# A decoder layer with two attentions and spline layers on eight cores: spline planes of one branch as a whole and a masked basis, weight differences on GpSimd, and changes in order around them

## The chip, the cores and the metric

One Trainium2 chip, eight cores. Each core computes one of eight sequences of the batch (256 tokens of 128 features) with the same program; nothing is exchanged. The time is the device time of the slowest core, in microseconds, as the median of several executions. A core's engines here are TensorE (PE, with its weight loads PEld), VectorE (DVE), ScalarE (ACT), GpSimd (POOL) and SyncE (SP, which issues all loads). Each has its own program, carried out strictly in order; they meet at semaphores.

## What is computed

Three residual blocks, each behind a layer norm:

```python
x = x + _L0_attn_ref(_layernorm(x), ...)                 # causal self-attention, 16 heads of 8
x = x + _L0_xattn_ref(_layernorm(x), ctx, ctx, mask, ...) # attention to ctx, with spline layers
x = x + _L0_ffn_ref(_layernorm(x), ...)                  # gated feed-forward, 384 wide
```

The second block makes queries, keys and values with one spline layer (`kan_linear`) over x and twice ctx, and ends in another:

```python
x = jnp.concatenate((q, k, v), axis=2)                   # q: normed x; k and v: ctx
base = jax.nn.silu(x2) @ base_w.T
bases = b_splines(x2, make_grid(in_f))                   # 8 cubic bases for each feature
sw = spline_w * spline_scaler[..., None]
spline = bases.reshape(x2.shape[0], -1) @ sw.reshape(sw.shape[0], -1).T
return base + spline
```

So for each feature there are nine "planes": eight spline bases and the silu. The 384 inputs are three pieces of 128; since k and v are both ctx, their weights can be summed.

## The kernel before

Everything is kept with features or tokens on 128 partitions. `NT` = 2 token tiles of 128 are worked on one behind the other. The order of the work on each engine is written out by hand, from line 684 (SP), 717 (GpSimd), 778 (ACT), 940 (TensorE) and in the VectorE block behind that; what matters for the time is which engine's program has what in front of what.

**Self-attention** runs in twelve units (one for each group of four heads in tile 0, two for each in tile 1). For a unit TensorE makes scores, VectorE the row maximum (L445), ACT the exponentials (L320), TensorE turns them (L333), and an eviction to `keys` follows on VectorE (L350) or, for the units in the tuple `(6, 10)`, on ACT (L356). `pe_values` multiplies with the values, `dve_divide` normalizes, `pe_flip` turns back and `project_out` (L973) projects.

**Spline planes.** Class `Splines`. A basis is symmetric, so it is made for knots k and k + 4 at once from a folded distance. ACT makes fold, distance, clip (or VectorE does) and squares; VectorE the cubes (L571, L572), the difference that is the basis (L582), and then four masked products for each pair of knots: basis times (x < knot) and basis times (x >= knot), L596. With `differences=True`, as the output's spline layer `out_kan` has it, the basis is written as a whole into plane k + 4 (L580) and only (x < knot) is made, into plane k (L592), and weights k hold the difference of weights k and k + 4. `order` is then `DIFFERENCE_STEPS`, otherwise `STEPS`. Each layer's ninth plane is silu, made as x (1 + tanh(x / 2)): ACT's tanh (L505), then a product and a sum on GpSimd (`pool_silu`, L538 and L540).

There are three: `ctx_kan`, `x_kan` (not `differences` before the change) and `out_kan`. All planes, weights and operands are float32.

**Spline weights.** `spl` holds the weights of pieces 0 (x), 1 and 2 (ctx) for the eight planes, `base` those of the silu. SP loads them in the order of L689 to L711. GpSimd scales and sums them, in order: for each of eight ctx planes a scaling of piece 1, one of piece 2 (L735) and their sum (L744), with the sum and scaling of `base` behind the fourth (L747, L749); the scalings of the eight x planes and of their `base` part (L735, L753); three of the output's weights (L757, L759); the silu of the ctx planes, the silu of the x planes; later the rest.

**TensorE around it.** `kan_qk` (L978) adds the queries' and keys' products of one plane after another, `kan_values` (L990) the values'. `i` counts the steps of the order, and the step with index 4 is the silu plane. Each step waits for its plane (`pe_wait`, L599) and its weight (`kan_w_ready`). Behind the self-attention come the ctx products, `norm2`, the first four steps of x for tile 0, the silu steps of ctx, then `kan_qk(x_kan, 0, 0, range(4, 9))`, which begins with the silu plane of x, tile 0, and the steps of tile 1; `rotate` (rope) and the cross-attention (`cross.pe_scores`, L298) follow, then `out_kan` and the feed-forward.

**Warm-up matmuls** (L177) multiply zeros to keep TensorE occupied.

Of the kernel before, what the change touches and what calls it, by code (L numbers as in the profile page):

```python
# [17 lines left out]
P = 128  # L18
# [80 lines left out]
def build(nc, a, out):  # L99
    with ExitStack() as ctx:  # L100
# [45 lines left out]
        idle_in = sb("idle_in", [P, 512], BF16)  # L146
# [12 lines left out]
        ld = {n: sem("ld_" + n) for n in ("x", "first", "qk_w", "masks", "attn", "uniform", "ctx", "scaler", "scaler_x", "base",  # L159
# [7 lines left out]
        ctx_v_scaled = sem("ctx_v_scaled")  # L167
        base_summed = sem("base_summed")
        kan_w_ready = [sem(f"kan_w_ready{n}") for n in range(2)]
# [4 lines left out]
        def warm_up(pe, n, bank, start=True):  # L174

            for _ in range(n):
                nc.tensor.matmul(bank[:], idle_in[:, 0:P], idle_in[:], start=start, stop=True, skip_group_check=True)  # L177
# [434 lines left out]
        def by_lanes(t):  # L612
# [4 lines left out]
                                 (6, 10), (x2_added.sem, 1))  # L617
# [10 lines left out]
        x_kan = Splines("x_kan", lambda t: norm2.xt[:, t], lambda t: (norm2.out.sem, t + 1), 2, beside(banks[6], banks[3]), clips_by_dve=(1,))  # L628
# [54 lines left out]
        with nc.Block() as block:  # L683
            @block.sync
            def _(sp):
# [9 lines left out]
                sp.dma_start(scaler[:, 1:3], a["scaler"][:, 1:3]).then_inc(ld["scaler"], 16)  # L695
                load_splines(1, 0)
                load_splines(2, 0)
# [20 lines left out]
            def _(pool):  # L718
# [20 lines left out]
                for i, c in enumerate(PLANE_ORDER):  # L739
                    scale(1, c, kan_w(1, c), ctx_scaled)  # L740
                    scale(2, c, spl[:, 2, c], ctx_v_scaled)
                    pool.wait_ge(ctx_scaled, i + 1)
                    pool.wait_ge(ctx_v_scaled, i + 1)
                    nc.gpsimd.tensor_tensor(kan_w(1, c), kan_w(1, c), spl[:, 2, c], ALU.add).then_inc(kan_w_ready[1], 1)  # L744
# [34 lines left out]
            def _(act):  # L779
# [80 lines left out]
                self_att.act_out(act, 10)  # L860
                self_att.act_values(act, 1, 0)
# [22 lines left out]
                act.wait_ge(x_kan.masked.sem, 4)  # L884
                x_kan.act_square(act, 1, 0)
                x_kan.act_tanh(act, 1)
                act.wait_ge(x_kan.masked.sem, NB)
# [53 lines left out]
            def _(pe):  # L941
# [35 lines left out]

                def kan_qk(source, w, t, steps, sides=range(2)):  # L978

                    for i in steps:  # L980
                        c = STEPS[i]
                        source.pe_wait(pe, t, i)
                        pe.wait_ge(kan_w_ready[w], i + 1)
# [6 lines left out]
                def kan_values(source, w, t, steps):  # L990

                    for i in steps:
                        c = STEPS[i]
                        source.pe_wait(pe, t, i)
                        pe.wait_ge(kan_w_ready[w], i + 1)
# [168 lines left out]
            def _(dve):  # L1164
# [48 lines left out]
                self_att.dve_out(dve, 2)  # L1213
                self_att.dve_max(dve, 4)
# [155 lines left out]
```

## Time and profile before

| | |
|---|---|
| median of 3 runs | 108.47 us (108.19 to 108.47) |
| profiled execution | 108.2 us |
| its span (core 3, the slowest) | 106.4 us; the cores 104.7 to 106.4 |
| busy on core 3 | PE 92.4 us, VectorE 79.1, ACT 64.8, GpSimd 53.9 |
| chain that ended last | PE 35%, GpSimd 23%, ACT 13%, VectorE 10%, DMA 8% |
| loads | 8.95 MB read, nearly all within the first 35 us |

The span is measured from the first to the last instruction of a core; the device time has 1.8 us more around it. Idle time of an engine is given in brackets behind the instruction that follows it, with what released it. A float32 product of 128x128x128 shows as two matmul records. "Granted clock" is the share of TensorE's full rate that it was given, 1.00 (2.4 GHz) or 0.50 (1.2 GHz), as a mean over a stretch.

### The profile page before, as it was taken

The numbers are of one execution on the slowest core, as the hardware profiler recorded it, in microseconds if no ns is written. First come the engines' busy times: TensorE is split into PE (matmuls) and PEld (weight loads), VectorE is DVE, ScalarE is ACT, GpSimd is POOL, SyncE is SP. The second block draws the span as 40 slices with busy tenths as digits, with TensorE's granted clock in tenths as the row PEclk, the third lists the DMA queues.
The fourth block names the chain that finished last, engine by engine and source line by source line (L and its number), as shares of the span: only waits on it lengthen the run. The fifth ranks groups of instructions, "written<-read, shape, count | busy, mean of one in ns | idle before, by whom it ended". The sixth has DMA issues, their size and how long they took to land.

```text
span 106.4 us, 2572 instructions; the slowest of 8 cores (104.7 to 106.4 us)
## 1 busy us (share of the span) xinstructions
PE 92.4 (87%) x873; PEld 71.3 (67%) x873; DVE 79.1 (74%) x286; ACT 64.8 (61%) x180; POOL 53.9 (51%) x74
## 2 busy tenths in 40 slices
PE   5999979689996849999999999998987969888891
PEld 2367537466774649999999797875754738555590
DVE  1938974849989855983998499969489798897641
ACT  5029993798985213949910365978849958471230
POOL 7140599999999999999420059990000110300000
PEclk9999999999999995799999999999999999999999
DMA  2699999999994000000000000000000000000001
GB/s 76 125 267 232 300 283 333 328 316 339 325 294 156 9 3 6 0 0 0 0 6 0 0 3 0 0 6 0 0 6 0 0 3 0 6 0 0 0 0 52
DMA packets 5581, 9.24 MB, mean 87 GB/s; under 512 B 448, under 2 KB 4672, under 8 KB 5568
## 3 DMA queue, kind: packets, MB, share of 16 engines
q1 hardware_dynamic: 5568, 9.08, 29.3%
q8 instruction: 7, 0.11, 0.4%
q14 instruction: 6, 0.05, 0.2%
HBM read 8.95 MB, written 0.13 MB: 85 GB/s over the span
## 4 chain that ended last, share of the span: by engine, by line
PE 35%; POOL 23%; ACT 13%; DVE 10%; DMA 8%; issue 4%; SPq 3%; POOLq 0%; DVEq 0%; ACTq 0%
POOL spl L735 14%; PE bank L985 14%; DMA spl<-in_spline 8%; POOL spl L744 8%; ACT probs L320 6%; PE bank L996 5%; PE bank L298 4%; DVE bank L467 3%; ACT keys L356 3%; PE bank L177 2%; PE bank L1018 2%; PE bank L333 2%; ACT ctx_kan_u L511 1%; PE bank L1027 1%; PE bank L1022 1%
## 5 line engine op out<-in xcount | busy, mean ns | idle before, releaser
L735 POOL TENSOR_TENSOR spl<-spl,scaler 128x384 f32<-128x384 f32 x24 | 23.4, 998 | 4.1 <-DMA spl<-in_spline 4.1
L333 PE MATMUL bank<-first,probs 128*128 128x128 f32 x112 | 18.7, 286 | 2.2 <-ACT keys L356 1.4
L320 ACT ACTIVATE probs<-bank,cross_row_max 128x256 f32<-128x256 f32 x32 | 13.4, 494 | 6.7 <-DVE cross_row_max L467 6.6
L333 PEld LDWEIGHTS bank<-first,probs 128*128 128x128 f32 x112 | 12.4, 140 | 7.3 <-ACT keys L356 2.5
L350 DVE COPY keys<-bank 128x512 f32<-128x512 f32 x18 | 12.3, 687 | 3.8 <-PE bank L333 3.8
L177 PE MATMUL bank<-idle_in 128*128 128x512 bf16 x43 | 14.0, 447 | 1.2 <-DVE idle_in L1203 1.2
L467 DVE CUSTOM_DVE_ANT_0 bank<-bank,mask_q 128x256 f32<-128x256 f32 x32 | 12.5, 458 | 2.1 <-PE bank L298 2.1
L320 ACT ACTIVATE probs<-bank,self_row_max 128x128 f32<-128x128 f32 (+1 forms) x32 | 11.0, 453 | 0.9 <-DVE self_row_max L445 0.9
L985 PE MATMUL bank<-ctx_kan_planes,spl 128*128 128x128 f32 x64 | 9.5, 301 | 2.0 <-POOL spl L744 2.0
L538 POOL TENSOR_TENSOR ctx_kan_planes<-ctx_kan_planes,cross_o_feat 128x128 f32<-128x128 f32 x2 | 0.9, 456 | 19.0 <-ACT ctx_kan_planes L505 19.0
L985 PEld LDWEIGHTS bank<-ctx_kan_planes,spl 128*128 128x128 f32 x64 | 8.7, 214 | 2.5 <-DVE ctx_kan_planes L596 2.1
L445 DVE TENSOR_REDUCE self_row_max<-bank 128x2 f32<-128x512 f32 (+1 forms) x12 | 7.7, 683 | 2.2 <-PE bank L298 2.2
L744 POOL TENSOR_TENSOR spl<-spl 128x384 f32<-128x384 f32 x8 | 8.0, 997 | 1.1
L177 PEld LDWEIGHTS bank<-idle_in 128*128 128x128 bf16 x43 | 4.8, 114 | 5.4 <-issue 3.0
L237 ACT ACTIVATE norm_xt<-bank 128x128 f32<-128x128 f32 x6 | 1.7, 278 | 10.9 <-PE bank L233 10.9
L985 PE MATMUL bank<-x_kan_planes,spl 128*128 128x128 f32 x64 | 8.1, 278 | 0.0
L985 PEld LDWEIGHTS bank<-x_kan_planes,spl 128*128 128x128 f32 x64 | 7.5, 192 | 0.2
L1012 PEld LDWEIGHTS bank<-kan_wo,ctx_kan_planes 128*128 128x128 f32 x36 | 4.9, 191 | 2.5 <-issue 2.3
L767 POOL TENSOR_SCALAR cross_q<-q_roped,first 128x128 f32<-128x128 f32 x4 | 2.3, 604 | 8.4 <-DVE q_roped L1190 8.4
L1012 PE MATMUL bank<-kan_wo,ctx_kan_planes 128*128 128x128 f32 x36 | 5.6, 282 | 0.7 <-DVE ctx_kan_planes L580 0.7
L356 ACT ACTIVATE keys<-bank 128x512 f32<-128x512 f32 x10 | 6.2, 616 | 0.0
L378 PE MATMUL bank<-keys,self_v_aug 128*32 128x128 f32 x96 | 3.9, 277 | 1.8 <-DVE keys L350 1.1
(148 smaller groups left out, 205.5 us busy)
## 6 DMA issues: line engine op xcount, KB each, us to landing
spl<-in_spline SPq DMA_DIRECT2D x12, 384.0 KB, 11.3
out_w<-in_out_w SPq DMA_DIRECT2D x1, 640.0 KB, 12.9
base<-in_base SPq DMA_DIRECT2D x1, 576.0 KB, 13.3
rope_c<-in_rope SPq DMA_DIRECT2D x1, 576.0 KB, 13.3
ffn_i<-in_ffn SPq DMA_DIRECT2D x1, 576.0 KB, 13.7
scaler<-in_scaler SPq DMA_DIRECT2D x1, 384.0 KB, 5.1
uniform<-in_uniform SPq DMA_DIRECT2D x1, 256.0 KB, 10.1
mask_q<-in_mask_q SPq DMA_DIRECT2D x1, 256.0 KB, 11.2
```

What stands on the lines that cost most here:

```text
L177: nc.tensor.matmul(bank[:], idle_in[:, 0:P], idle_in[:], start=start, stop=True, skip_group_check=True)
L320: nc.scalar.activation(probs[u % len(probs)][:, at], self.score_bank(u)[:, at], ACT.Exp, bias=self.row_max[t][:, h:h + 1], scale=self.sign ...
L333: last = nc.tensor.transpose(o[:, c:c + P], probs[u % len(probs)][:, (n * nk + kt) * P:(n * nk + kt + 1) * P], ident)
L350: nc.vector.tensor_copy(dst, src).then_inc(self.out_by_dve, 1)
L356: nc.scalar.activation(dst, src, ACT.Copy).then_inc(self.out_by_act, 1)
L445: nc.vector.tensor_reduce(self.row_max[t][:, h:h + len(ls)], self.score_bank(u)[:].rearrange("p (n k) -> p n k", n=len(ls)), AX.X, ALU.max ...
L467: nc.vector.tensor_tensor_reduce(o[:, n, :], o[:, n, :], mask_q[:, t], -1.0, -LEAST, ALU.add, ALU.min, self.row_max[t][:, h:h + 1]).then_i ...
L735: nc.gpsimd.tensor_tensor(dst, spl[:, r, c], scaler[:, r], ALU.mult).then_inc(done, 1)
L744: nc.gpsimd.tensor_tensor(kan_w(1, c), kan_w(1, c), spl[:, 2, c], ALU.add).then_inc(kan_w_ready[1], 1)
L985: last = nc.tensor.matmul(kan_place[t][n], kan_w(w, c)[:, n * D:(n + 1) * D], source.planes[t][:, c], start=(source is ctx_kan and i == 0 ...
L996: last = nc.tensor.matmul(kan_v[t], source.planes[t][:, c], kan_w(w, c)[:, 2 * D:3 * D], start=(source is ctx_kan and i == t == 0), stop=F ...
L1012: last = nc.tensor.matmul(out_place[t], out_kan.planes[t][:, c], kan_wo[:, c, :], start=(i == 0), stop=(i == KP - 1), skip_group_check=True)
```

## The change

In GpSimd's program: the first two ctx sums go to VectorE (`first_sums`, between the evictions of units 2 and 3); the silu of the ctx planes moves in between the x weights; `x_kan` gets `differences=True`, so that the four x weights k become differences (a subtraction behind the scaling, for k = 0 to 3), in the order `DIFFERENCE_STEPS`; the silu of the x planes comes behind all x weights; the three steps on the output's weights move behind that. The load of the ctx scalers is split into two, piece 2 behind the first load of weights. Unit 11 of the self-attention is evicted by ACT. TensorE takes the first four value steps of ctx and the projection ahead of the ctx steps 7 and 8, and has two more warm-up matmuls behind each of three units. The warm-up operand is 128 columns read four times. The waits of ACT on the x planes' counts follow the smaller number of planes.

```diff
-        x_kan = Splines("x_kan", ..., clips_by_dve=(1,))
+        x_kan = Splines("x_kan", ..., clips_by_dve=(1,),
+                        differences=True)
...
-                                 (6, 10), (x2_added.sem, 1))
+                                 (6, 10, 11), (x2_added.sem, 1))
...
-                sp.dma_start(scaler[:, 1:3], a["scaler"][:, 1:3]).then_inc(ld["scaler"], 16)
+                sp.dma_start(scaler[:, 1], a["scaler"][:, 1]).then_inc(ld["scaler"], 16)
                 load_splines(1, 0)
+                sp.dma_start(scaler[:, 2], a["scaler"][:, 2]).then_inc(ld["scaler_v"], 16)
                 load_splines(2, 0)
...
                 for i, c in enumerate(PLANE_ORDER):
                     scale(1, c, kan_w(1, c), ctx_scaled)
+                    if i == 0:
+                        pool.wait_ge(ld["scaler_v"], 16)
                     scale(2, c, spl[:, 2, c], ctx_v_scaled)
-                    pool.wait_ge(ctx_scaled, i + 1)
-                    pool.wait_ge(ctx_v_scaled, i + 1)
-                    nc.gpsimd.tensor_tensor(kan_w(1, c), kan_w(1, c), spl[:, 2, c], ALU.add).then_inc(kan_w_ready[1], 1)
+                    if i >= 2:
+                        pool.wait_ge(ctx_scaled, i + 1)
+                        pool.wait_ge(ctx_v_scaled, i + 1)
+                        nc.gpsimd.tensor_tensor(kan_w(1, c), kan_w(1, c), spl[:, 2, c], ALU.add).then_inc(kan_w_ready[1], 1)
                     if i == 3:
                         pool.wait_ge(ld["base"], 16)
...
-                for c in STEPS:
+                n_scaled = 0
+                for c in DIFFERENCE_STEPS:
                     if c == NB:
                         nc.gpsimd.tensor_scalar(kan_w(0, NB), base[:, 0], 0.5, None, ALU.mult).then_inc(kan_w_ready[0], 1)
+                        for t in range(NT):
+                            ctx_kan.pool_silu(pool, t)
+                    elif c >= NB // 2:
+                        scale(0, c, kan_w(0, c), kan_w_ready[0])
                     else:
-                        scale(0, c, kan_w(0, c), kan_w_ready[0])
+                        scale(0, c, kan_w(0, c), x_scaled)
+                        n_scaled += 1
+                        pool.wait_ge(x_scaled, n_scaled)
+                        pool.wait_ge(kan_w_ready[0], DIFFERENCE_STEPS.index(c + NB // 2) + 1)
+                        nc.gpsimd.tensor_tensor(kan_w(0, c), kan_w(0, c), kan_w(0, c + NB // 2), ALU.subtract).then_inc(kan_w_ready[0], 1)
+                for t in range(NT):
+                    x_kan.pool_silu(pool, t)
                 pool.wait_ge(ld["out"], 16)
                 nc.gpsimd.tensor_scalar(kan_wo[:, NB], out_w[:, NB], 0.5, None, ALU.mult).then_inc(out_w_ready, 1)
                 for c in range(2):
                     nc.gpsimd.tensor_tensor(kan_wo[:, c], out_w[:, c], out_w[:, KP], ALU.mult).then_inc(out_w_ready, 1)
-                for t in range(NT):
-                    ctx_kan.pool_silu(pool, t)
-                for t in range(NT):
-                    x_kan.pool_silu(pool, t)
...
                 for u in range(3):
                     self_att.pe_turn(pe, u)
+                    warm_up(pe, 2, banks[5])
...
                 self_att.pe_turn_out(pe, 1)
+                kan_values(ctx_kan, 1, 0, range(0, 2))
+                self_att.pe_flip(pe, 1)
+                kan_values(ctx_kan, 1, 0, range(2, 4))
+                project_out(1)
                 kan_qk(ctx_kan, 1, 0, range(7, 9))
-                self_att.pe_flip(pe, 1)
-                kan_values(ctx_kan, 1, 0, range(0, 2))
-                project_out(1)
-                kan_values(ctx_kan, 1, 0, range(2, 4))
                 norm2.pe(pe, 0)
...
+                def first_sums():
+                    for i, c in enumerate(PLANE_ORDER[:2]):
+                        dve.wait_ge(ctx_scaled, i + 1)
+                        dve.wait_ge(ctx_v_scaled, i + 1)
+                        nc.vector.tensor_tensor(kan_w(1, c), kan_w(1, c), spl[:, 2, c], ALU.add).then_inc(first_kan_w_ready, 1)
...
                 self_att.dve_out(dve, 2)
+                first_sums()
                 self_att.dve_max(dve, 4)
...
-                self_att.dve_out(dve, 11)
```

## Rows read from the trace of the kernel before

**Rows 1.** The spans of the cores, of the eight the slowest and core 6:

```profile
core 3: 106.4 us, clock 0.984
...
core 6: 105.9 us, clock 0.999
```

**Rows 2.** Timeline of GpSimd on core 3 (start us, us, engine, line, operation, tiles):

```profile
12.84 1.00 POOL L735 TENSOR_TENSOR spl<-spl,scaler 128x384 f32<-128x384 f32 x1 [0.79 <-DMA spl<-in_spline]
...
14.94 1.95 POOL L735 TENSOR_TENSOR spl<-spl,scaler 128x384 f32<-128x384 f32 x2
...
17.98 1.96 POOL L735 TENSOR_TENSOR spl<-spl,scaler 128x384 f32<-128x384 f32 x2
...
24.12 1.00 POOL L747 TENSOR_TENSOR base<-base 128x384 f32<-128x384 f32 x1
...
38.57 3.86 POOL L735 TENSOR_TENSOR spl<-spl,scaler 128x384 f32<-128x384 f32 x4
...
47.39 0.52 POOL L757 TENSOR_SCALAR kan_wo<-out_w 128x128 f32<-128x128 f32 x1
...
48.71 0.45 POOL L538 TENSOR_TENSOR ctx_kan_planes<-ctx_kan_planes,ctx_t 128x128 f32<-128x128 f32 x1
...
51.14 0.46 POOL L540 TENSOR_TENSOR x_kan_planes<-x_kan_planes,norm_xt 128x128 f32<-128x128 f32 x1
```

**Rows 3.** The same of core 6:

```profile
24.06 1.00 POOL L747 TENSOR_TENSOR base<-base 128x384 f32<-128x384 f32 x1 [0.30 <-DMA base<-in_base]
...
51.16 0.46 POOL L540 TENSOR_TENSOR x_kan_planes<-x_kan_planes,norm_xt 128x128 f32<-128x128 f32 x1
```

**Rows 4.** Timeline of TensorE on core 6:

```profile
38.73 0.68 PE L985 MATMUL bank<-ctx_kan_planes,spl 128*128 128x128 f32 x4 [1.61 <-POOL spl L744]
...
51.67 0.71 PE L985 MATMUL bank<-x_kan_planes,base 128*128 128x128 f32 x4
...
59.32 1.15 PE L298 MATMUL bank<-cross_k,cross_q 32*128 32x256 f32 x16
```

**Rows 5.** Timeline of TensorE on core 3:

```profile
15.80 0.61 PE L432 MATMUL bank<-masks 128*128 128x256 bf16 x4 [0.71 <-ACT probs L320]
...
34.19 0.64 PE L378 MATMUL bank<-keys,self_v_aug 128*32 128x128 f32 x16 [0.89 <-DVE keys L350]
...
38.76 0.68 PE L985 MATMUL bank<-ctx_kan_planes,spl 128*128 128x128 f32 x4 [1.95 <-POOL spl L744]
...
52.14 0.61 PE L985 MATMUL bank<-x_kan_planes,base 128*128 128x128 f32 x4
...
59.95 1.15 PE L298 MATMUL bank<-cross_k,cross_q 32*128 32x256 f32 x16
```

**Rows 6.** One stretch of core 3: busy us by engine, granted clock, DMA share, GB/s:

```profile
41.00:42.00 1.00, 1.00 (x7) 1.00 (x6) 0.90 (x5) 0.06 (x1) 1.00 (x2) 0.50 0.00 0
```

**Rows 7.** Timeline of the DMA issues on core 3, the load of base:

```profile
10.63 0.96 SPq L704 DMA_DIRECT2D base<-in_base  x1
```

**Rows 8.** The page's DMA issues, the last number the us to landing:

```profile
base<-in_base SPq DMA_DIRECT2D x1, 576.0 KB, 13.3
```

**Rows 9.** VectorE's groups by shape, core 3 (count, busy us, mean ns, idle before):

```profile
L1195 DVE TENSOR_TENSOR spl<-spl,bank 128x384 f32<-128x384 f32 x1 | 0.6, 555 | 0.2 <-PE bank L1022 0.2
...
L596 DVE SCALAR_TENSOR_TENSOR x_kan_planes<-norm_xt,bank 128x128 f32<-128x128 f32 x16 | 3.5, 280 | 0.1
```

**Rows 10.** Timeline of VectorE on core 3, a row maximum:

```profile
17.50 0.69 DVE L445 TENSOR_REDUCE self_row_max<-bank 128x2 f32<-128x512 f32 x1 [1.68 <-PE bank L298]
```

**Rows 11.** Timeline of TensorE on core 7:

```profile
38.84 1.19 PE L985 MATMUL bank<-ctx_kan_planes,spl 128*128 128x128 f32 x4 [2.35 <-POOL spl L744]
```

**Rows 12.** Two stretches of core 7, columns as in rows 6:

```profile
39.00:40.00 1.00, 1.00 (x5) 1.00 (x6) 0.00 (x0) 0.00 (x0) 1.00 (x2) 0.50 0.04 8
...
41.00:42.00 1.00, 1.00 (x8) 1.00 (x8) 0.05 (x1) 0.15 (x1) 1.00 (x2) 0.63 0.00 0
```

**Rows 13.** View of the tile spl on core 3, durations min/median/max ns:

```profile
L735 POOL TENSOR_TENSOR spl<-spl,scaler x24: 990/997/1017, 11.1 to 46.4; 128x384 f32<-128x384 f32 x24
```

More of the change, by code:

```diff
@@ L143, in build @@
         ffn_i = sb("ffn_i", [P, 3, FT * P], I32)
-        idle_in = sb("idle_in", [P, 512], BF16)
+        idle_in = sb("idle_in", [P, P], BF16)
         exp_table = sb("exp_table", [P, 1])
@@ L157, in build @@
         ffn_w = sb("ffn_w", [P, 3, FT * P])
-        ld = {n: sem("ld_" + n) for n in ("x", "first", "qk_w", "masks", "attn", "uniform", "ctx", "scaler", "scaler_x", "base",
+        ld = {n: sem("ld_" + n) for n in ("x", "first", "qk_w", "masks", "attn", "uniform", "ctx", "scaler", "scaler_v", "scaler_x", "base",
                                           "rope", "mask_q", "out", "ffn")}
@@ L167, in build @@
         ctx_v_scaled = sem("ctx_v_scaled")
+        x_scaled = sem("x_scaled")
         base_summed = sem("base_summed")
+        first_kan_w_ready = sem("first_kan_w_ready")
         kan_w_ready = [sem(f"kan_w_ready{n}") for n in range(2)]
@@ L176, in warm_up @@
             for _ in range(n):
-                nc.tensor.matmul(bank[:], idle_in[:, 0:P], idle_in[:], start=start, stop=True, skip_group_check=True)
+                nc.tensor.matmul(bank[:].rearrange("p (n q) -> p n q", n=4), idle_in[:], idle_in[:].unsqueeze(1).broadcast_to([P, 4, P]), start=start, stop=True, skip_group_check=True)
         class Norm:
@@ L627, in build @@
         ctx_kan = Splines("ctx_kan", lambda t: ctx_t[:, t * P:(t + 1) * P], lambda t: (ld["ctx"], 16), 1, beside(banks[7], banks[7]))
-        x_kan = Splines("x_kan", lambda t: norm2.xt[:, t], lambda t: (norm2.out.sem, t + 1), 2, beside(banks[6], banks[3]), clips_by_dve=(1,))
+        x_kan = Splines("x_kan", lambda t: norm2.xt[:, t], lambda t: (norm2.out.sem, t + 1), 2, beside(banks[6], banks[3]), clips_by_dve=(1,),
+                        differences=True)
         out_kan = Splines("out_kan", lambda t: cross.o_feat[:, t], lambda t: (cross.flipped_out.sem, t + 1), 2, beside(banks[5], banks[1]),
@@ L860, in _ @@
                 self_att.act_out(act, 10)
+                self_att.act_out(act, 11)
                 self_att.act_values(act, 1, 0)
@@ L883, in _ @@
                     x_kan.act_distance(act, 1, n)
-                act.wait_ge(x_kan.masked.sem, 4)
+                act.wait_ge(x_kan.masked.sem, 2)
                 x_kan.act_square(act, 1, 0)
                 x_kan.act_tanh(act, 1)
-                act.wait_ge(x_kan.masked.sem, NB)
+                act.wait_ge(x_kan.masked.sem, NB - 2)
                 x_kan.act_square(act, 1, 1)
@@ L976, in project_out, with weights_wait @@
                     nc.tensor.matmul(proj_place[t], self_att.o_feat[:, t], w_proj, start=False, stop=True).then_inc(self_proj.sem, 1)
+                def weights_wait(w, i):
+                    if w and i < 2:
+                        pe.wait_ge(first_kan_w_ready, i + 1)
+                    else:
+                        pe.wait_ge(kan_w_ready[w], i - 1 if w else i + 1)
                 def kan_qk(source, w, t, steps, sides=range(2)):
                     for i in steps:
-                        c = STEPS[i]
+                        c = source.order[i]
                         source.pe_wait(pe, t, i)
-                        pe.wait_ge(kan_w_ready[w], i + 1)
+                        weights_wait(w, i)
                         for n in sides:
@@ L992, in kan_values @@
                     for i in steps:
-                        c = STEPS[i]
+                        c = source.order[i]
                         source.pe_wait(pe, t, i)
-                        pe.wait_ge(kan_w_ready[w], i + 1)
+                        weights_wait(w, i)
                         last = nc.tensor.matmul(kan_v[t], source.planes[t][:, c], kan_w(w, c)[:, 2 * D:3 * D],
```

## The prediction, made before the change was run

> **What bounds the kernel now.** I read the spans of the cores first: core 3 is the slowest with 106.4 us, core 6 has 105.9 [rows 1]. Then GpSimd, in order of time on core 3: from 12.84 us on no instruction of it has an idle time in front, until the silu step of the x branch's first token tile ends at 51.14 + 0.46 = 51.60 [rows 2]. The reader should see the rhythm there: two scalings (1.95 us), a pause for the semaphores and a sum, together 17.98 - 14.94 = 3.04 for each plane of the ctx weights.
>
> Who waits for that end? On core 6 GpSimd ends the same step at 51.16 + 0.46 = 51.62 [rows 3], and TensorE starts the product that needs it (x branch, tile 0, silu plane, the fifth step) at 51.67 [rows 4]: GpSimd sets this moment, called T below. On core 3 TensorE arrives only at 52.14 [rows 5], half a microsecond behind GpSimd, since its clock stood at half (0.50 from 41 to 42 us, [rows 6]). From T to the first cross-attention scores core 6 needs 59.32 - 51.67 = 7.65 us [rows 4], core 3 59.95 - 52.14 = 7.81 [rows 5]; from there to the end it is 46.5 us on both (105.9 - 59.32, 106.4 - 59.95). So the span is T plus constants, and T is GpSimd's work.
>
> A second limit lies ahead of it. The load of `base` is issued at 10.63 [rows 7] and lands 13.3 us later [rows 8], at 23.9 on core 3; GpSimd reaches its sum at 24.12 [rows 2], 0.2 us behind. On core 6 that sum already waits 0.30 us for the load and starts at 24.06 [rows 3].
>
> **The change, part by part.** *Two ctx sums move to VectorE.* A sum with its pause costs GpSimd 3.04 less two scaling steps; four of those take 3.86 [rows 2], so 3.04 - 1.93 = 1.1 us, and 2.2 for two. But GpSimd would then stand at the sum of `base` at 24.12 - 2.2 = 21.9, and the load lands at 23.9: the bytes ahead of it are the same, the split of the scaler adds one issue. So this part is worth 0.2 us on core 3 and nothing on core 6, and all behind that sum keeps its time, the last ctx weight too.
>
> *The sums on VectorE.* The nearest row is a product of two 128x384 operands, one in PSUM, at 0.555 us [rows 9]; two are 1.1. They stand between the eviction of unit 2 and the row maximum of unit 4, and wait for GpSimd's second pair of scalings, which ends at 12.84 + 3 x 0.97 = 15.75. So they end at about 16.9, and that maximum starts at 17.50, released by TensorE behind 1.68 us of idle [rows 10]. They cost nothing; behind them are queued the maximum and ACT's exponentials, which would be late by up to 1.1 us if the cover were gone, and GpSimd's order ahead of T depends on neither.
>
> *The first output weights* (a scaling by 0.5, two products) move behind the x silu: 48.71 - 47.39 = 1.3 us less ahead of T [rows 2]. TensorE takes them at the very end.
>
> *The ctx silu* moves in between the x weights: the same four instructions, still ahead of the x silu, so nothing in the sum.
>
> *Four differences of x weights* are new on GpSimd, all in front of the x silu in its program, each behind the scaling whose result it takes, with two waits. No row has them; the ctx sum is the same shape, in place, with two waits: 1.1 us, so 4.5 for four (4 x 1.11). Below, four bare scaling steps: 3.9. Above, a pause of 0.14 (the ctx pause: 3.04 - 1.93 - 0.97) once more for the second wait: 5.0. I take 4.5, since the ctx sum differs in the arithmetic alone.
>
> *The x planes:* eight of sixteen masked products on VectorE go, 0.28 us each [rows 9], some 2 us with their overlap left out. None lies on the path as long as T is GpSimd's; TensorE waits longer instead. The planes of the last part come behind the rope products, which wait for TensorE.
>
> *The eviction of unit 11 to ACT, the order of the ctx products, six warm-up matmuls* bring TensorE forward. The eviction on VectorE held the values of the last group for 0.89 us, and the products that now go ahead of the last ctx weight fill most of the 1.95 us in front of 38.76 [rows 5]. The warm-ups lie in TensorE's wait for exponentials, which still leaves 0.71 us at 15.80 [rows 5]; if that cover were gone they would delay self-attention by up to the 1.3 us that they last (estimate: 0.22 each), and T not at all. So all of this makes TensorE earlier at T, and T the same. On core 3 it removes the 0.5 us by which TensorE was behind.
>
> *The sum for T.* 4.5 - 1.3 - 0 = +3.2 us on core 6. On core 3 4.5 - 1.3 - 0.2 = +3.0, of which 0.5 replaces TensorE's lateness, and its 7.81 becomes 7.65: +2.4.
>
> *One stall goes, a longer one comes.* TensorE has little to wait for between 39 us and the x silu. I estimate that it stands there by 49: the ctx silu ends behind four x scalings, two differences and the scaling of `base` (38.4 + 3.86 + 2 x 1.1 + (47.39 - 38.57 - 2 x 3.86 = 1.1) + (51.14 - 48.71) x 4/5 = 47.5, [rows 2]), and two groups of ctx products follow. The x silu comes at 51.6 + 3.0 = 54.6 on core 3 and 54.9 on core 6: nearly 6 us idle. What idle time does to the clock is in rows. On core 7 TensorE resumes at 38.84 after 2.35 us without work [rows 11], and the granted clock is 0.50 from 39 to 40 and 0.63 on the mean from 41 to 42 [rows 12], so half until 41.7: 2.9 us at 1.2 in place of 2.4 GHz, a loss of 1.45. On core 3 a gap of 1.95 us was followed by the half level too [rows 5, 6]; on core 6 one of 1.61 [rows 4] was not: its mean clock is 0.999 [rows 1]. With 6 us I take every core to resume at half rate, and since the products behind T are TensorE's own work, the loss goes through whole: 1.5 us, bounds 0 and 2.9 (twice core 7's).
>
> Core 6: 105.9 + 3.2 + 1.5 = 110.6. Core 3: 106.4 + 2.4 + 1.5 = 110.3. The profiled execution took 108.2 us, 1.8 outside of its span of 106.4: 110.6 + 1.8 = 112.4. It is 0.27 under the median of 108.47, so 112.6.
>
> **The rivals.** *A, the load comes sooner.* If `base` landed by 21.9, the two sums would count, and T would move by 3.2 - 2.2 = +1.0 on core 6: 112.6 - 2.2 = 110.4. For it: the sum's cover of 0.2 us on core 3 shows that the margin is thin in both directions. Against: on core 6 GpSimd waits for the load already, and nothing ahead of it in the queue is dropped. Chance 0.08.
>
> *B, the clock costs nothing:* TensorE is back at full rate before T, or the waits for VectorE's rope products hide the loss. 112.6 - 1.5 = 111.1. For it: core 6's gap, which cost nothing; against: cores 3 and 7. Chance 0.10.
>
> *C, GpSimd slows beside VectorE.* The masked products of x now read two SBUF operands, where one lay in PSUM; six of them run while GpSimd is on the path. If it stood still for each, 6 x 0.28 = 1.7 us more: 114.3. Against: its 24 scalings took 990 to 1017 ns, whatever VectorE did beside them [rows 13]. Chance 0.06. The Trainium skill ("GPSIMD Engine Reference", key points) says that GpSimd shares its SBUF interfaces with VectorE and contends with VectorE's instructions that have two SBUF inputs; no run here has such a pair beside a scaling yet.
>
> *D, not slower.* The mechanism is the price of a difference. What leaves GpSimd ahead of T is 1.3 us, or 3.5 together with A, so four differences are free below 0.33 us each, or below 0.88 with A. At VectorE's 0.555 [rows 9], and with A, T moves by 4 x 0.6 - 3.5 = -1.1 us, and with a gap too short for the clock that gives 108.5 - 0.5 - 1.1 = 106.9. For it: nothing in GpSimd's rows; against: the same engine and shape took 1.0. Chance 0.05.
>
> **How the numbers follow.** Forecast 0.68, A 0.08, B 0.10, C 0.06, D 0.05, and 0.03 for the clock at its upper bound (112.6 + 1.4 = 114.0). The range goes from A's 110.4 to C's 114.3, and the bounds of the differences (112.0 to 113.1) lie within. A measurement of this kernel can tell some 0.3% (0.33 us) from no change. All cases but D are slower by more, and D with the clock lost would be near 108.4: slower 0.94, same 0.02, faster 0.04.
>
> **What would show it.** The sum of `base` on GpSimd gets an idle time of about 2 us in front of it, released by the load, and starts at 23.9 to 24.1 as it does now. The x silu of tile 0 ends at 54.6 to 54.9. TensorE idles 4 us or more ahead of the silu step, released by GpSimd, with a granted clock of 0.50 right behind. From the first scores to the end it is still 46.5 us. The prediction is wrong if the sum of `base` starts near 22 us, if a difference steps in under 0.9 us, or if TensorE comes to the silu step after GpSimd.

## The result, and the profile after

The changed kernel takes 112.86 us in the median of four runs (112.34 to 113.10); the kernel before took 108.34 beside it. The ratio is 1.0416, 95% interval 1.0371 to 1.0461: slower, and 0.26 us above the predicted 112.6. (The ratios, here and further down, leave out runs in which one die was slower than the other at a lower clock, and runs over 1.5% above the fastest of the same kernel, so a ratio can differ from that of two medians.)

The spans of the cores after, the slowest (core 1), core 3 and core 6, answering to [rows 1]:

```profile
core 1: 111.3 us, clock 0.969
...
core 3: 110.3 us, clock 0.969
...
core 6: 110.4 us, clock 0.969
```

The profiled run took 113.1 us, again 1.8 outside of its slowest span. Cores 6 and 3 stand at 110.4 and 110.3, where the prediction had 110.6 and 110.3; but the time is set by core 1, which had been one of the quicker ones (105.0).

The steps of the prediction, core by core, in us from the span's start (T is the start of TensorE's silu step of x, tile 0):

| | base sum starts | x silu ends | T | first scores | T to scores | span |
|---|---|---|---|---|---|---|
| core 6 before | 24.06 | 51.62 | 51.67 | 59.32 | 7.65 | 105.9 |
| core 6 after | 23.66 | 54.38 | 54.44 | 63.95 | 9.51 | 110.4 |
| core 3 before | 24.12 | 51.60 | 52.14 | 59.95 | 7.81 | 106.4 |
| core 3 after | 22.67 | 53.50 | 53.56 | 63.82 | 10.26 | 110.3 |
| core 1 before | 23.32 | 50.90 | 50.95 | 58.59 | 7.64 | 105.0 |
| core 1 after | 23.58 | 54.34 | 54.40 | 64.84 | 10.44 | 111.3 |

Timeline of GpSimd on core 6 after, answering to [rows 2, 3] (L739 scales, L754 is the sum of base, L771 a difference, L542 the end of a silu):

```profile
23.66 1.00 POOL L754 TENSOR_TENSOR base<-base 128x384 f32<-128x384 f32 x1 [0.90 <-DMA base<-in_base]
...
38.13 2.91 POOL L739 TENSOR_TENSOR spl<-spl,scaler 128x384 f32<-128x384 f32 x3
41.12 1.00 POOL L771 TENSOR_TENSOR spl<-spl 128x384 f32<-128x384 f32 x1
42.08 1.00 POOL L739 TENSOR_TENSOR spl<-spl,scaler 128x384 f32<-128x384 f32 x1
43.16 1.00 POOL L771 TENSOR_TENSOR spl<-spl 128x384 f32<-128x384 f32 x1
44.13 1.17 POOL L761 TENSOR_SCALAR base<-base 128x384 f32<-128x384 f32 x1
...
47.17 3.00 POOL L739 TENSOR_TENSOR spl<-spl,scaler 128x384 f32<-128x384 f32 x3
50.25 1.12 POOL L771 TENSOR_TENSOR spl<-spl 128x384 f32<-128x384 f32 x1
51.33 1.04 POOL L739 TENSOR_TENSOR spl<-spl,scaler 128x384 f32<-128x384 f32 x1
52.45 0.99 POOL L771 TENSOR_TENSOR spl<-spl 128x384 f32<-128x384 f32 x1
53.40 0.45 POOL L540 TENSOR_TENSOR x_kan_planes<-x_kan_planes,norm_xt 128x128 f32<-128x128 f32 x1
53.93 0.45 POOL L542 TENSOR_TENSOR x_kan_planes<-x_kan_planes,norm_xt 128x128 f32<-128x128 f32 x1
```

The first row is the limit that the prediction named: GpSimd now stands 0.90 us in front of the sum of base, released by the load (0.77 to 2.15 on the eight cores). The rest is the price of the differences. Four scalings in a row took 3.86 us before [rows 2]. Less these, the stretch from 38.13 to 44.13 holds 6.00 - 3.86 = 2.1 us for two, the one from 47.17 to 53.40 another 6.23 - 3.86 = 2.4: 4.5 for four. From the start of the base sum to the end of the x silu core 6 needed 51.62 - 24.06 = 27.6 us and needs 54.38 - 23.66 = 30.7 now, so +3.2: 4.5 - 1.3, as worked out.

TensorE on core 6 after, answering to [rows 4]:

```profile
48.21 0.39 PE L1017 MATMUL bank<-base,ctx_kan_planes 128*128 128x128 f32 x2
54.44 1.22 PE L1006 MATMUL bank<-x_kan_planes,base 128*128 128x128 f32 x4 [5.84 <-POOL x_kan_planes L542]
55.45 5.23 PE L1006 MATMUL bank<-x_kan_planes,spl 128*128 128x128 f32 x32
...
63.95 1.15 PE L300 MATMUL bank<-cross_k,cross_q 32*128 32x256 f32 x16
```

It is done at 48.6, idles 5.84 us for GpSimd, and the silu step itself takes 1.22 where it took 0.71. The same on core 1:

```profile
54.40 1.22 PE L1006 MATMUL bank<-x_kan_planes,base 128*128 128x128 f32 x4 [5.86 <-POOL x_kan_planes L542]
55.41 6.16 PE L1006 MATMUL bank<-x_kan_planes,spl 128*128 128x128 f32 x32
...
64.84 1.15 PE L300 MATMUL bank<-cross_k,cross_q 32*128 32x256 f32 x16
```

Both cores resume within 0.04 us of each other, yet core 1 has its scores 0.89 us later. Stretches of core 6, then of core 1 (busy us by engine, granted clock, DMA share, GB/s):

```profile
51.00:52.00 1.00, 0.00 (x0) 0.00 (x0) 1.00 (x2) 0.00 (x0) 1.00 (x2) 0.88 0.00 0
...
57.00:58.00 1.00, 1.00 (x6) 1.00 (x6) 0.00 (x0) 0.00 (x0) 0.00 (x0) 0.50 0.00 0
58.00:59.00 1.00, 1.00 (x9) 1.00 (x8) 0.00 (x0) 0.00 (x0) 0.00 (x0) 0.71 0.08 16
59.00:60.00 1.00, 1.00 (x12) 1.00 (x11) 0.99 (x5) 0.00 (x0) 0.00 (x0) 1.00 0.00 0
```

```profile
53.00:54.00 1.00, 0.00 (x0) 0.00 (x0) 0.86 (x4) 0.26 (x1) 0.92 (x3) 0.83 0.00 0
...
59.00:60.00 1.00, 1.00 (x7) 1.00 (x6) 0.86 (x5) 0.00 (x0) 0.00 (x0) 0.50 0.00 0
60.00:61.00 1.00, 1.00 (x9) 1.00 (x9) 0.90 (x4) 0.00 (x0) 0.00 (x0) 0.76 0.00 0
61.00:62.00 1.00, 1.00 (x12) 1.00 (x11) 0.89 (x4) 0.00 (x0) 0.00 (x0) 1.00 0.00 0
```

A mean of 0.88 in 51 to 52 puts the fall to 1.2 GHz at 51.8 on core 6, and 0.71 in 58 to 59 the return to 2.4 GHz at 58.6. On core 1, 0.83 in 53 to 54 and 0.76 in 60 to 61 put them at 53.7 and 60.5. So both cores stand at half for 6.8 us; what differs is where the fall lies in the idle gap, 3.2 us behind its beginning on core 6 (48.6) and 5.1 us on core 1 (48.5). The part of the half-rate stretch that lies in the gap costs nothing. TensorE worked at 1.2 GHz for 4.1 and 6.1 us behind T (54.44 to 58.6, 54.40 to 60.5). Half of that, 2.1 and 3.0, would be the loss, and T to the scores grew by 9.51 - 7.65 = 1.9 and 10.44 - 7.64 = 2.8. This is where the slowest core comes from.

The two sums on VectorE (L1197) and the scalings beside them, view of the tile spl on core 1, durations min/median/max in ns:

```profile
L739 POOL TENSOR_TENSOR spl<-spl,scaler x24: 993/1000/1366, 10.1 to 51.3; 128x384 f32<-128x384 f32 x24
...
L1197 DVE TENSOR_TENSOR spl<-spl x2: 546/798/1049, 15.5 to 16.5; 128x384 f32<-128x384 f32 x2
```

Against 990 to 1017 for every scaling on core 3 before [rows 13], and at most 1045 on any core, one scaling now takes 1366, and one of the two sums 1049 instead of 546. These are two meetings and not one: the first sum (15.50 to 16.55) takes 1049 beside scalings of the usual length, the second takes its 546 beside the scaling of 1366. It costs nothing here: GpSimd gets to the sum of base early anyway.

### The profile page after: what moved, and what is told of

Same layout as the page of the kernel before. It is cut to its first block, busy times and chain, and to the rows that moved or that the text cites. A ratio compares the mean times of both kernels' runs of the same rounds, so it can differ in the third digit from the quotient of the medians.

```text
span 111.3 us, 2590 instructions; the slowest of 8 cores (109.7 to 111.3 us)
## 1 busy us (share of the span) xinstructions
PE 94.5 (85%) x879; PEld 72.9 (66%) x879; DVE 83.2 (75%) x279; ACT 65.5 (59%) x181; POOL 56.6 (51%) x76
## 3 DMA queue, kind: packets, MB, share of 16 engines
q1 hardware_dynamic: 5712, 9.08, 28.0%
## 4 chain that ended last, share of the span: by engine, by line
POOL 25%; PE 24%; ACT 13%; DMA 11%; DVE 10%; SPq 8%; issue 6%; POOLq 0%; DVEq 0%; ACTq 0%
POOL spl L739 12%; DMA base<-in_base 11%; PE bank L1006 8%; ACT probs L322 5%; SPq L690 4%; PE bank L300 4%; POOL spl L771 4%; POOL spl L751 4%; DVE bank L469 3%; ACT keys L358 3%; PE bank L179 2%; PE bank L1039 2%; PE bank L335 2%; ACT ctx_kan_u L513 1%; PE bank L1048 1%
## 5 line engine op out<-in xcount | busy, mean ns | idle before, releaser
L739 POOL TENSOR_TENSOR spl<-spl,scaler 128x384 f32<-128x384 f32 x24 | 24.0, 1022 | 3.9 <-DMA spl<-in_spline 3.9
L179 PE MATMUL bank<-idle_in 128*128 128x512 bf16 x49 | 15.8, 438 | 1.0 <-DVE idle_in L1231 1.0
L352 DVE COPY keys<-bank 128x512 f32<-128x512 f32 x17 | 11.6, 688 | 3.8 <-PE bank L335 3.8
L1006 PE MATMUL bank<-x_kan_planes,spl 128*128 128x128 f32 x64 | 10.2, 329 | 0.0
L1006 PEld LDWEIGHTS bank<-x_kan_planes,spl 128*128 128x128 f32 x64 | 10.0, 246 | 0.0
L179 PEld LDWEIGHTS bank<-idle_in 128*128 128x128 bf16 x49 | 5.6, 115 | 5.2 <-issue 3.0
L1006 PE MATMUL bank<-ctx_kan_planes,spl 128*128 128x128 f32 x64 | 8.5, 279 | 0.1
L1006 PEld LDWEIGHTS bank<-ctx_kan_planes,spl 128*128 128x128 f32 x64 | 7.7, 192 | 0.7 <-issue 0.7
L1006 PE MATMUL bank<-x_kan_planes,base 128*128 128x128 f32 x8 | 1.8, 368 | 5.9 <-POOL x_kan_planes L542 5.9
L822 ACT ACTIVATE cross_q<-q_roped,first 128x128 f32<-128x128 f32 x4 | 1.3, 389 | 9.1 <-DVE q_roped L1218 9.1
L751 POOL TENSOR_TENSOR spl<-spl 128x384 f32<-128x384 f32 x6 | 6.0, 1001 | 0.9
```

The source lines that it names most:

```text
L179: nc.tensor.matmul(bank[:].rearrange("p (n q) -> p n q", n=4), idle_in[:], idle_in[:].unsqueeze(1).broadcast_to([P, 4, P]), start=start, s ...
L352: nc.vector.tensor_copy(dst, src).then_inc(self.out_by_dve, 1)
L739: nc.gpsimd.tensor_tensor(dst, spl[:, r, c], scaler[:, r], ALU.mult).then_inc(done, 1)
L1006: last = nc.tensor.matmul(kan_place[t][n], kan_w(w, c)[:, n * D:(n + 1) * D], source.planes[t][:, c], start=(source is ctx_kan and i == 0 ...
```

## The experiments

**1. The change without the differences.** The x branch goes back to two masked products per knot and eight scaled weights; everything else of the change stays.

```diff
-        x_kan = Splines("x_kan", ..., clips_by_dve=(1,), differences=True)
+        x_kan = Splines("x_kan", ..., clips_by_dve=(1,))
...
-                for c in DIFFERENCE_STEPS:
+                for c in STEPS:
...
-                        nc.gpsimd.tensor_tensor(kan_w(0, c), kan_w(0, c), kan_w(0, c + NB // 2), ALU.subtract)...
```

> The changed kernel without the differences: the x branch keeps its two masked products per basis and GpSimd scales its eight weights and nothing more; all other parts of the change stay. Theory (T, the end of the x silu on GpSimd, sets the span): GpSimd's stretch from the sum of base to that end was 30.7 us, it loses four differences of 1.1 us and becomes 26.2, T comes to 49 to 50 us, TensorE waits about 1 us for it at most, and T plus 7.65 to the scores plus 46.5 gives a span near 104 and a time near 106.2 us (107.5 if the clock still falls). Rival (the new order on TensorE, the eviction on ACT or the sums on VectorE cost the time): no better than 108.3, most of the 112.9 stays.

106.72 us (106.06 to 107.38), ratio 0.9881 [0.9795, 0.9966]. The whole loss goes with the differences, 5.8 us by the two ratios (1.0416 - 0.9881 = 0.0535 of 108.3); without them the change is a small gain, about 1%. GpSimd, then TensorE, on its slowest core, 4:

```profile
25.18 1.00 POOL L753 TENSOR_TENSOR base<-base 128x384 f32<-128x384 f32 x1 [2.72 <-DMA base<-in_base]
```

```profile
51.48 0.71 PE L998 MATMUL bank<-x_kan_planes,base 128*128 128x128 f32 x4 [1.36 <-POOL x_kan_planes L542]
```

GpSimd waits 2.72 us for base on this core (0.54 to 2.56 on the others), more than the 2.2 us that the two sums were reckoned at, and TensorE's idle time of 1.36 us costs no clock (1.000 on all cores; T to scores is 7.64).

**2. TensorE kept busy.** The changed kernel with 20 matmuls on zeros in the gap.

```diff
+                warm_up(pe, 20, banks[5])
                 kan_qk(x_kan, 0, 0, range(4, 9))
```

> The changed kernel with twenty warm-up matmuls (4.4 us at full rate) put into TensorE's program ahead of the x silu step, where it idles 5.0 to 5.9 us. Theory (the idle time costs TensorE its clock): T stays at 53.6 to 54.4, the granted clock stays at 1.00, T to the scores goes back from 9.1 to 10.4 us to 7.65, the slowest core is at 108.6 and the time at 110.4 us. Rival (what follows T is late for VectorE's or ACT's sake, the clock falls beside it): T to the scores stays above 9 us and the time at 112.8.

111.05 us, ratio 1.0299 [1.0234, 1.0365], 1.3 us less than the changed kernel by the ratios. TensorE on core 1, and a stretch of it:

```profile
48.98 4.48 PE L179 MATMUL bank<-idle_in 128*128 128x512 bf16 x20
54.18 0.71 PE L1006 MATMUL bank<-x_kan_planes,base 128*128 128x128 f32 x4 [0.72 <-POOL x_kan_planes L542]
```

```profile
55.00:56.00 1.00, 1.00 (x12) 1.00 (x11) 0.00 (x0) 0.00 (x0) 1.00 (x3) 1.00 0.06 16
```

The half clock is gone, T to scores is 7.55 us on every core instead of 9.1 to 10.4, and T stays where GpSimd puts it, 0.05 to 0.06 us behind the x silu. That end came 0.5 us later here on the mean of the cores, since the load of base landed later in this execution, so the ratios show less than the clock had cost. The clock was a loss of its own behind T, and the rest, about 3%, is GpSimd's lateness.

**3. The load of base sooner,** issued behind the second pair of weight loads.

```diff
                 load_splines(2, 1)
+                sp.dma_start(base[:], a["base"]).then_inc(ld["base"], 16)
...
-                sp.dma_start(base[:], a["base"]).then_inc(ld["base"], 16)
```

> The changed kernel with the load of base issued four loads of weights sooner, behind the second pair. Theory (the two sums that left GpSimd were eaten by the wait for this load, 0.8 to 2.2 us on the eight cores): the sum of base has no idle time in front, T comes 0.8 to 2.1 us sooner on each core, and the time is near 111.5 us, the clock still lost behind a gap of 4 us. Rival (the loads are late as a whole, so the weights that are now behind base make GpSimd wait in its place): T and the time unchanged, 112.8 us, with waits of about 1 us for spline weights behind the sum of base.

Ratio 1.0352 [1.0302, 1.0402], from runs of 111.67 to 111.99 us. GpSimd, then TensorE, on core 0:

```profile
21.98 1.01 POOL L754 TENSOR_TENSOR base<-base 128x384 f32<-128x384 f32 x1
```

```profile
52.92 1.22 PE L1006 MATMUL bank<-x_kan_planes,base 128*128 128x128 f32 x4 [5.06 <-POOL x_kan_planes L542]
```

The wait for base is gone on all cores, T comes 0.8 us sooner there (52.92 for 53.74), and the clock still halves. The wait for base in the changed kernel was 0.8 to 2.15 us by core, and not all of it comes back in T. On the mean of the cores the sum of base starts at 22.3 us here, 23.2 in the changed kernel and 23.8 in the kernel before, so even with the load out of the way the two sums are worth 1.5 us and not the 2.2 of rival A.

**4. The differences alone,** on the kernel before.

```diff
+                        differences=True)
...
+                        nc.gpsimd.tensor_tensor(kan_w(0, c), kan_w(0, c), kan_w(0, c + NB // 2), ALU.subtract)...
```

> The kernel before with the differences alone: whole and masked basis for the x branch, four subtractions behind their scalings on GpSimd, ACT's counts to match; loads, sums, silus and TensorE's order as before. Theory (differences at 1.1 us each ahead of the x silu, nothing taken away): T moves by 4.5 us to about 56, TensorE idles some 4 us and loses its clock, and the time is 114.5 to 115.5 us. Rival (the differences hide behind other work and the order of the rest costs the time): 108.3 to 110 us.

115.41 us, ratio 1.0680 [1.0611, 1.0749]. TensorE on core 3:

```profile
54.10 1.22 PE L994 MATMUL bank<-ctx_kan_planes,base 128*128 128x128 f32 x4 [3.87 <-POOL ctx_kan_planes L541]
...
56.82 0.78 PE L994 MATMUL bank<-x_kan_planes,base 128*128 128x128 f32 x4
```

Here even the ctx silu is late, TensorE idles 3.87 us for it and falls to half (1.22 for the same four matmuls), and comes to the x silu step 0.75 us behind GpSimd (56.07). GpSimd's own delay is 56.07 - 51.60 = 4.5 us, but its sum of base had started 0.3 us sooner (23.80 for 24.12). Counted from there the four differences cost 4.6 to 4.8 us on the eight cores (a stretch of 32.2 to 32.3 for 27.5 to 27.6), without the 1.3 that the other moves give back. Not all of the time is T: from the first scores to the end it is 46.9 to 47.6 us here instead of 46.5, which was not followed up.

**5. Without differences and with base sooner** (experiments 1 and 3 together).

> The changed kernel without the differences and with the load of base issued four loads sooner. Theory (GpSimd's program up to the x silu sets the span, and the wait for base, 0.5 to 2.7 us on the eight cores of the run without differences, is the next thing in it): no wait at the sum of base, T about 1.4 us sooner, near 48.8 us, with less than 1 us of idle for TensorE, time 105.2 us (104.6 to 106). Rival (TensorE's own arrival sets T as soon as GpSimd is sooner): T moves by less than 0.7 us and the time is 106 to 106.7.

105.01 us, ratio 0.9712 [0.9684, 0.9741]: the best version of all, 3.1 us under the kernel before. GpSimd, then TensorE, on its slowest core, 2:

```profile
23.24 1.00 POOL L753 TENSOR_TENSOR base<-base 128x384 f32<-128x384 f32 x1
```

```profile
49.56 0.71 PE L998 MATMUL bank<-x_kan_planes,base 128*128 128x128 f32 x4 [1.31 <-POOL x_kan_planes L542]
```

**6. The differences on VectorE** in the changed kernel: weights 0 and 1 behind the ctx planes, 2 and 3 behind the third part of the x planes.

```diff
-                        nc.gpsimd.tensor_tensor(kan_w(0, c), kan_w(0, c), kan_w(0, c + NB // 2), ALU.subtract)...
...
+                x_differences(0, 1)
...
                 x_kan.dve_planes(dve, 1, 0)
+                x_differences(2, 3)
```

> The changed kernel with its four differences made by VectorE in place of GpSimd, two behind the last ctx planes and two ahead of the rope products; whole and masked planes stay. Theory (what costs is the place on GpSimd ahead of the x silu): T as in the run without differences, 49 to 51.5 us, TensorE idle for 1 to 1.5 us, granted clock 1.00, time 106.3 us, each subtraction some 0.55 us or up to 1.1 beside a scaling. Rival (differences cost wherever they are made, since TensorE needs their weights late): T or the scores are later, time over 108.

Ratio 1.0059 [1.0023, 1.0095], from four runs of 108.28 to 109.00 us. In the other six one or two cores stood at a granted clock of 0.969, and they took 110.6 to 111.3, so the gain on the changed kernel is smaller than this ratio in most executions. T returned to 50.3 to 51.9, but T to scores is 9.56 us at full clock on five cores of the profiled run: TensorE now waits behind T. Products behind T on core 2, then on core 7:

```profile
54.57 5.08 PE L1007 MATMUL bank<-x_kan_planes,spl 128*128 128x128 f32 x24 [0.62 <-DVE spl L1204]
```

```profile
54.82 2.94 PE L1007 MATMUL bank<-x_kan_planes,spl 128*128 128x128 f32 x24 [1.35 <-DVE spl L1204]
```

Both wait for VectorE's differences (L1204). Ahead of T both had idled alike, 1.87 and 1.86 us; yet on core 2, and on core 5 with the same 1.87, the clock fell to half at 52.3 and stayed there to 59, and T to scores came to 11.3 and 11.6 us, while core 7 kept its full clock (9.16).

**7. The x silu sooner** on GpSimd, behind the ctx silu and ahead of the last two differences.

```diff
                         for t in range(NT):
                             ctx_kan.pool_silu(pool, t)
+                        x_kan.pool_silu(pool, 0)
```

> The changed kernel with the silu of the x branch's tile 0 moved on GpSimd from behind all x weights to behind the silu of ctx, so ahead of the last two scalings with whole planes and the last two differences. Theory (T is set by the order on GpSimd; what is late next is the last difference, at the same 54 us, with one step left in place of five): the silu step starts near 48.7 us, TensorE waits in several shorter pieces of up to 2 us, the end of tile 0's steps comes 1.8 us sooner, the clock is lost less or not at all, and the time is 109.5 us (108.5 to 111). Rival (the total work of GpSimd counts and not its order): 112.8 us.

112.43 us, ratio 1.0399 [1.0360, 1.0437]: practically the changed kernel. Theory missed by 3 us. TensorE on core 7:

```profile
49.52 0.66 PE L1006 MATMUL bank<-x_kan_planes,base 128*128 128x128 f32 x4
50.56 0.68 PE L1006 MATMUL bank<-x_kan_planes,spl 128*128 128x128 f32 x4 [0.39 <-DVE x_kan_planes L594]
51.56 0.68 PE L1006 MATMUL bank<-x_kan_planes,spl 128*128 128x128 f32 x4 [0.32 <-POOL spl L739]
53.64 0.68 PE L1006 MATMUL bank<-x_kan_planes,spl 128*128 128x128 f32 x4 [1.39 <-POOL spl L772]
55.79 4.61 PE L1006 MATMUL bank<-x_kan_planes,spl 128*128 128x128 f32 x20 [1.47 <-POOL spl L772]
```

T is 4.8 us sooner than on this core of the changed kernel (54.27), but TensorE now waits for the differences themselves (L772) one by one. GpSimd's list ahead of the last of them is as long as the one ahead of the x silu had been, and that one ends at 55.64. The clock falls behind four gaps of 0.3 to 1.5 us as it did behind the one long gap: the granted clock is at half from 55.2 to 62.0 us, and the 20 products behind the last gap take 4.61 us.

**8. The differences on VectorE with base sooner** (6 and 3 together).

> The changed kernel with its differences made by VectorE and the load of base issued four loads sooner: both causes that the theory names are taken away and everything else of the change is kept. Theory: T near 48.8 us and time 105.2 us as without differences, or up to 0.3 us less for the eight masked products that VectorE doesn't make. Rival (the subtractions delay VectorE's rope products or the planes): 0.5 us or more above the run without differences.

107.59 us, ratio 0.9946 [0.9920, 0.9973]: 2.6 us above experiment 5. TensorE on core 3, then VectorE and GpSimd:

```profile
50.20 1.06 PE L1007 MATMUL bank<-x_kan_planes,spl 128*128 128x128 f32 x8
52.75 3.20 PE L1007 MATMUL bank<-x_kan_planes,spl 128*128 128x128 f32 x24 [1.50 <-DVE spl L1204]
```

```profile
44.51 2.14 DVE L595 SCALAR_TENSOR_TENSOR x_kan_planes<-norm_xt,x_kan_planes 128x128 f32<-128x128 f32 x2
...
51.38 0.49 DVE L595 SCALAR_TENSOR_TENSOR x_kan_planes<-norm_xt,x_kan_planes 128x128 f32<-128x128 f32 x2
51.80 1.54 DVE L1204 TENSOR_TENSOR spl<-spl 128x384 f32<-128x384 f32 x2
```

```profile
44.50 3.96 POOL L740 TENSOR_TENSOR spl<-spl,scaler 128x384 f32<-128x384 f32 x4
```

TensorE waits 1.50 us for the last two differences, which VectorE reaches only at 51.80. In VectorE's program they stand behind the x planes, and these are late as well: VectorE's first pair of masked products, beside GpSimd's scalings, takes 2.14 us, a later pair without one beside it 0.49, and VectorE has no idle time in front of an instruction from 39.6 to 53.3.

**9 and 10. The two sums back on GpSimd,** in the kernel without differences, with the load of base late (9) and sooner (10).

```diff
-                    if i >= 2:
-                        pool.wait_ge(ctx_scaled, i + 1)
-                        pool.wait_ge(ctx_v_scaled, i + 1)
-                        nc.gpsimd.tensor_tensor(kan_w(1, c), kan_w(1, c), spl[:, 2, c], ALU.add).then_inc(kan_w_ready[1], 1)
+                    pool.wait_ge(ctx_scaled, i + 1)
+                    pool.wait_ge(ctx_v_scaled, i + 1)
+                    nc.gpsimd.tensor_tensor(kan_w(1, c), kan_w(1, c), spl[:, 2, c], ALU.add).then_inc(kan_w_ready[1], 1)
...
-                first_sums()
```

> The changed kernel without the four differences, as in the first experiment, and with the first two sums of the ctx weights back on GpSimd. Theory (the prediction's step that the sums are covered by the load of base): the 2.2 us that they cost GpSimd fall into its wait for that load, which in the first experiment was 1.87 to 2.72 us on the slower cores (1, 3, 4, 7) and 0.54 to 1.33 on the others. So the slowest core stays, the others come up to it, and the time is 106.7 to 107.1 us, the sum of base starting at 23.9 to 25.2 with a wait of 0.6 us or less. Rival (moving the sums is worth its full 2.2 us even behind this load): 108.9 us.

> The same with the load of base issued behind the second pair of weight loads, so that GpSimd does not wait for it. Theory: now the two sums have no cover. The sum of base starts 2.2 us later than in the kernel without differences and with the sooner load (21.9 to 23.2 there), the x silu and the end with it: 105.0 + 2.2 = 107.2 us, or up to 0.5 more where the clock falls behind TensorE's wait for the last ctx weight, and no sooner than the kernel with the late load. Rival (the sums are hidden elsewhere, or VectorE loses as much as GpSimd gains): within 0.5 us of 105.0.

Ratios 0.9885 [0.9832, 0.9939] and 0.9909 [0.9875, 0.9944]. GpSimd on core 2 of the first and on core 6, the slowest, of the second:

```profile
24.22 1.00 POOL L752 TENSOR_TENSOR base<-base 128x384 f32<-128x384 f32 x1 [0.65 <-DMA base<-in_base]
```

```profile
25.06 0.99 POOL L752 TENSOR_TENSOR base<-base 128x384 f32<-128x384 f32 x1
```

Four kernels make a square (each ratio is to the kernel before that ran beside it; the four did not all run side by side):

| ratio to before | base late | base sooner |
|---|---|---|
| sums on GpSimd | 0.9885 (9) | 0.9909 (10) |
| sums on VectorE | 0.9881 (1) | 0.9712 (5) |

Either step alone is worth nothing that can be told; both together are worth 0.9885 - 0.9712 = 0.0173, 1.9 us. On the mean of the eight cores the sum of base starts at 23.8 in kernel 10 and at 22.5 in kernel 5, 1.3 us apart rather than 2.2, since GpSimd waits 4.5 us for its first weight loads in kernel 5 and 3.8 in kernel 10: part of the time freed goes there, as in experiment 3.

## Why the prediction was right, and where its terms were off

**GpSimd sets T: right.** The x silu ends 0.05 to 0.06 us ahead of TensorE's step on every core, TensorE idles 5.0 to 5.9 us for it, having come there by 48.9 at the latest (the prediction had 49), and in experiment 2, which filled the gap, T still followed the x silu. From the first scores to the end it is 46.45 to 46.58 us, as forecast.

**Four differences at 4.5 us: right,** by the rows of core 6 above, and by experiment 1, which leaves them out and whose stretch from the base sum to the end of the x silu is 4.5 us shorter (26.24 to 26.33 for 30.72 to 30.83 on the eight cores). Experiment 4 has them at 4.6 to 4.8. The choice of the ctx sum as the nearest row held. Rival D, a cheap difference, is out: the smallest step on core 6 is 0.96 us (41.12 to 42.08).

**The out weights moved, -1.3: right** as part of the +3.2 on core 6, and by experiment 1, where the stretch from the base sum to the end of the x silu is 1.3 us shorter than before (49.22 - 22.94 = 26.3 us on core 0, 27.6 before).

**The two sums worth 0 to 0.2 us: right in mechanism, off in place.** They are hidden behind the load of base, as the square shows. But the prediction let that sum start at 23.9 to 24.1, and it started at 22.7 to 23.7, since the load landed sooner: a part of rival A, 0.4 us on core 6 and 1.45 on core 3. T so moved by 2.8 us on core 6 (54.44 - 51.67) instead of 3.2, and by 1.4 on core 3 (53.56 - 52.14) instead of 2.5. (The prediction's +2.4 for core 3 also holds the 0.16 that its way from T to the scores was to lose; its terms, 3.0 - 0.5 - 0.16, make 2.3.)

**The clock at 1.5 us: the term that was mis-sized.** The prediction took the length of half rate from core 7's gap, 2.9 us behind it [rows 12]; the whole stretch at half is 3.4 us there (38.3 to 41.7), of which 0.5 still lay in the gap. After the change it is 6.8 us on seven cores and 3.4 on core 4, and the fall comes 2.2 to 5.1 us into the gap. Behind T TensorE so worked at half for 4.1 us on core 6 and 6.1 on core 1, and T to scores grew by 1.4 us at the least (core 2, 9.08 for 7.64) and 2.8 at the most (core 1). That 1.5 comes near the smaller of these is luck: a stretch twice as long lay partly in a longer gap. Core 1, which decides, has the upper bound of 2.9 that the prediction gave a chance of 0.03. Rival B, a clock that costs nothing, is out by experiment 2.

**The two errors cancelled.** On core 6 the span came out 0.2 us below the forecast: -0.4 for the load, +0.4 for the clock, and the rest behind the scores (46.45 for 46.58). The slowest core was another one, 0.7 us above the 110.6, with a T that moved by 3.45 us and with 6.1 us at half rate behind it; its profiled run took 113.1, and the median lies 0.24 below that, where the prediction had added 0.27. So the forecast was right by its steps to some 0.7 us, and closer than that only by chance.

**Rival C, GpSimd slowed by VectorE: real, but mostly the other way round.** The largest scaling went from 1.02 to 1.37 us beside VectorE's sum, while beside the masked products of x GpSimd lost about 0.1 us (3.00 for three scalings where 2.91 is usual, 3.96 for four in experiment 8 where 3.87 is). Beside the planes it is VectorE that pays. Its masked products of x on core 1 after, durations min/median/max in ns:

```profile
L594 DVE SCALAR_TENSOR_TENSOR x_kan_planes<-norm_xt,x_kan_planes x8: 278/292/1078, 44.2 to 61.5; 128x128 f32<-128x128 f32 x8
```

The median is 292, but the slowest takes 1078. The Trainium skill ("GPSIMD Engine Reference", key points) states this contention for VectorE instructions with two SBUF inputs; the trace agrees (0.55 and 1.05 us for the two equal sums). Which side waits is not always the same: the sum of 1.05 met scalings of the usual length, the sum of 0.55 the scaling of 1.37.

**Plane products on VectorE off the path: right.** With half of them dropped TensorE still came to T ahead of GpSimd and waited; and in experiments 6 and 8, where VectorE's differences became the bound, the path went through VectorE at once.

What stays open: why the clock falls 2 us later in core 1's gap than in core 6's, which began within 0.1 us of it. A place for VectorE's last two differences ahead of the x planes was not tried. Nor were the moves that bring TensorE forward (the eviction of unit 11, the order of the ctx products, the warm-ups) tried apart; what the traces show is that in the kernel before five of eight cores have a stretch at half rate well ahead of T (beginning between 14 and 17 or between 38 and 41 us), four in experiment 4, which lacks these moves, and none in the changed kernel.

## What to carry to other kernels

Work saved on an engine off the path (products on VectorE) and paid for on the one that sets it (subtractions on GpSimd) cost here the full price of the payment, plus the clock that TensorE lost while it waited. Where two releasers end within a few tenths of a microsecond of each other, as the sums and the load of base did, moving one is worth little or nothing: look for the second before costing an edit, and move both. Bringing one step of the late engine forward only moves the wait to the next step on its list: ask when the last piece is ready, not the first.

## What was not expected of the hardware

TensorE's stay at 1.2 GHz was equally long, 6.8 us, on two cores with an idle gap of 5.8 us, but it began 3.2 us into the gap on one and 5.1 us into it on the other, so that 4.1 and 6.1 us of it fell on work. Four short gaps of 0.39, 0.32, 1.39 and 1.47 us between products (experiment 7) were followed by it as well, while a single gap of 1.3 to 1.4 us in experiments 1, 5 and 9 was not; gaps of 1.86 and 1.87 us (experiment 6) went either way.

VectorE's instructions lost more beside GpSimd than GpSimd's did beside VectorE: a pair of masked products went from 0.49 to 2.14 us, a sum from 0.55 to 1.05, while four scalings went from 3.87 to 3.96; the largest loss of a single scaling was 0.37 us. Even an instruction with one SBUF operand pays: the clip of the x distances, on core 1 after,

```profile
L566 DVE TENSOR_SCALAR x_kan_far<-x_kan_u x2: 1056/1067/1078, 47.2 to 50.4; 128x256 f32<-128x256 f32 x2
```

takes 1.07 us in the median, where the same line of the kernel before took 0.29 on core 3 (L564, 278 to 294 ns, from 51.0 on, when GpSimd had no scalings left).

The landing of one load moves by about a microsecond and more between cores and executions (in one run of experiment 1 the sum of base, released by it, starts at 22.6 us on core 6 and at 25.2 on core 4), so a margin of 0.2 us read from one trace is no margin.
